# ScalarE's copies one group later in a tile, and the second half of masks and placements moved behind the second and third group

## The diff under test

For tiles behind the first, VectorE writes the second half of the masks for tile t+2 after the second group instead of at the end of the tile, and TensorE places the second half of the keys after the third group instead of at the end. ScalarE copies the turned rows after the second group's scaling instead of the first's, and keeps the two halves of layer 1 after the third and fourth group's scaling instead of the second and third's. TensorE runs `layer1_pooled` after the second group's sum instead of before it. The first tile keeps its order but for the copy of turned rows.

```diff
--- before.py
+++ after.py
@@ -957,12 +957,14 @@
                     for i in range(2):
                         weigh(group(i), t, ALU.is_ge, from_begin, True, i)
                         find_own_places(i, t + 1)
+                    if t + 2 < TILES:
+                        find_places(t + 2, 1)
                     with dve.Fori(2, rounds) as r:
                         weigh(group(r), t, ALU.is_ge, from_begin, True, r)
                     with dve.Fori(rounds, g1 - g0) as r:
                         weigh(group(r), t, ALU.is_ge, from_begin, True)
-                if t + 2 < TILES:
-                    find_places(t + 2, 1)
+                if t == 0:
+                    find_places(2, 1)
                 if t and t + 1 < TILES:
                     layer1_stats(t - 1)
                 if t < TILES - 1:
@@ -1281,13 +1283,13 @@
                                      scale=last_weight[:, 0:1]).then_inc(last_ready, 1)
                 for i in range(GROUPS):
                     scale_rows(g0 + i, t)
-                    if i == 0:
+                    if i == 1:
                         act.wait_ge(turned, t + 1)
                         n = 3 * P if t else 2 * P
                         nc.scalar.activation(both_T[:, 0:n], turn_ps[:, 0:n], ACT.Copy).then_inc(both_kept, 1)
-                    elif t and i < 3:
-                        keep_layer1(t - 1, 4 * i - 4)
-                    elif i == 1:
+                    if t and i >= 2:
+                        keep_layer1(t - 1, 4 * i - 8)
+                    elif i == 1 and t == 0:
                         keep_rows(1)
                 with act.Fori(g0 + GROUPS, g1) as g:
                     scale_rows(g, t)
@@ -1564,17 +1566,19 @@
                 nc.tensor.transpose(turn_ps[:, P:2 * P], own[:, 1, :], ident[:, :]).then_inc(turned, 1)
                 if t + 1 < TILES:
                     place_own(0, t + 1)
-                if t:
-                    layer1_pooled(t - 1)
                 add_rows(g0 + 1, t)
                 if t + 1 < TILES:
                     place_own(1, t + 1)
+                if t:
+                    layer1_pooled(t - 1)
                 if t == 0:
                     place_keys(1, 0)
                     place_keys(1, 1)
                 elif t + 2 < TILES:
                     place_keys(t + 2, 0)
                 add_rows(g0 + 2, t)
+                if t and t + 2 < TILES:
+                    place_keys(t + 2, 1)
                 layer1_own(t, range(0, 4))
                 add_rows(g0 + 3, t)
                 if t == 0:
@@ -1582,8 +1586,8 @@
                 layer1_own(t, range(4, M1))
                 with pe.Fori(g0 + GROUPS, g1) as g:
                     add_rows(g, t)
-                if t + 2 < TILES:
-                    place_keys(t + 2, 1)
+                if t == 0:
+                    place_keys(2, 1)
                 if t == TILES - 1:
                     keep_busy(3)
                 add_end(t)
```

## What the kernel has to compute

```python
items_emb = item_table[items]                       # 2048 x 128
user_emb = user_table[users]                        # 2048 x 128
hist_emb = user_table[history_users]                # 2048 x 100 x 128
scores = jnp.einsum('bhd,bd->bh', hist_emb, user_emb)
user_his_emb = jnp.einsum('bh,bhd->bd', scores, hist_emb)
x = jnp.concatenate([items_emb, user_his_emb, user_emb], axis=1)
x = _dice(_batchnorm(x @ W1 + b1, g1, be1), a1)     # 384 -> 1024
x = _dice(_batchnorm(x @ W2 + b2, g2, be2), a2)     # 1024 -> 512
return x @ W3 + b3
```

## Where the time went without the edit

| | before |
|---|---|
| median of 3 runs | 756.42 us (756.38 to 758.13) |
| the profiled execution | 754.41 us, span 752.6 us |
| granted TensorE clock, mean | 0.841 |
| busy: PE, VectorE, ScalarE, GpSimd | 571.0, 511.5, 344.1, 498.1 us |
| the 432 gathers (L525) | 418.9 us busy, 970 ns each |

### Its profile

One profiled execution on the slowest core, in us unless ns is written; L12 is line 12 of the kernel. 1 busy time (PEld: TensorE's weight loads), 2 busy tenths in 40 slices (PEclk: granted clock), 3 DMA queues, 4 the chain that ended last, 5 costly groups with the idle time before them and its releaser, 6 DMA issues.

```text
span 752.6 us, 13818 instructions
## 1 busy us (share of the span) xinstructions
PE 571.0 (76%) x3161; PEld 455.5 (61%) x3161; DVE 511.5 (68%) x1339; ACT 344.1 (46%) x879; POOL 498.1 (66%) x580
## 2 busy tenths in 40 slices
PE   3475687667767776858676875967748989999998
PEld 3462456445545564637454663755627988888888
DVE  8674747384747565665837566585565799998477
ACT  4032344334434252525343443434526778785276
POOL 7677777777777777777777777777774534800055
PEclk9787597859787888878795986879869999999999
DMA  6412221222211221222121212212221000000000
GB/s 203 120 53 54 52 54 50 53 53 54 53 53 50 53 53 51 53 53 53 50 53 50 53 51 53 53 51 53 54 54 36 1 1 2 0 1 1 0 1 1
DMA packets 17229, 34.51 MB, mean 46 GB/s; under 512 B 8104, under 2 KB 8400, under 8 KB 17168
## 3 DMA queue, kind: packets, MB, share of 16 engines
q0 software_dynamic: 14208, 29.13, 15.2%
q1 hardware_dynamic: 2960, 4.67, 1.9%
HBM read 33.76 MB, written 0.01 MB: 45 GB/s over the span
## 4 chain that ended last, share of the span: by engine, by line
PE 28%; issue 26%; DMA 17%; POOL 13%; DVE 8%; ACT 4%; ACTq 1%; POOLq 1%; DVEq 1%
DMA rows<-in_L_rec_user_table_dram,slot_idx 17%; PE ps L1604 13%; POOL rows L525 13%; PE ps L1528 2%; PE ps L1439 2%; ACT scaled L1253 2%; PE ps L1619 1%; PE ps L1541 1%; PE ps L1561 1%; DVE prod L839 1%; PE ps L1688 1%; PE ps L1508 1%; ACTq L1253 1%; DVE work L845 1%; PE ps L1699 1%
## 5 line engine op out<-in xcount | busy, mean ns | idle before, releaser
L525 POOL DMA_INDIRECT rows<-in_L_rec_user_table_dram,slot_idx x432 | 418.9, 970 | 134.1 <-issue 104.8
L1528 PE MATMUL ps<-scaled,ident 128*128 (+1 forms) x204 | 137.2, 762 | 125.6 <-ACT scaled L1253 125.6
L1253 ACT ACTIVATE scaled<-rows,work (+1 forms) x408 | 130.8, 397 | 136.8 <-DVE work L849 122.2
L839 DVE TENSOR_TENSOR prod<-rows,ps 128x512 f32<-128x512 f32 x122 | 83.4, 684 | 147.7 <-POOLq L532 143.4
L1528 PEld LDWEIGHTS ps<-scaled,ident 128*128 128x128 f32 x204 | 36.9, 226 | 167.6 <-issue 157.1
L1604 PE MATMUL ps<-h,w 128*128 128x256 f32 (+1 forms) x576 | 113.3, 356 | 1.0 <-DVE h L1069 1.0
L1604 PEld LDWEIGHTS ps<-h,w 128*128 128x128 f32 x576 | 99.6, 190 | 12.8 <-issue 1.2
L845 DVE TENSOR_REDUCE work<-prod 128x512 f32 (+1 forms) x122 | 83.6, 685 | 9.7 <-DVE prod L839 0.2
L1439 PEld LDWEIGHTS ps<-wide,h 128*128 128x128 f32 x512 | 74.7, 228 | 14.0 <-issue 14.0
L1439 PE MATMUL ps<-wide,h 128*128 128x104 f32 x512 | 74.3, 309 | 1.1 <-DVE h L716 1.1
L1499 PEld LDWEIGHTS ps<-both_T,w 128*128 128x128 f32 x512 | 62.0, 192 | 13.9 <-issue 13.9
(11 more groups left out here) (234 smaller groups left out, 928.5 us busy)
## 6 DMA issues: line engine op xcount, KB each, us to landing
rows<-in_L_rec_user_table_dram,slot_idx POOLq DMA_INDIRECT x432, 2.5
w<-in_L_rec_W_dram SPq DMA_DIRECT2D x1, 2048.0 KB, 16.3
w<-in_L_rec_W_dram SPq DMA_DIRECT2D x1, 1536.0 KB, 8.3
h<-in_r_history_users_dram SPq DMA_DIRECT2D x2, 400.0 KB, 3.6
wide<-in_L_rec_user_table_dram,own_idx POOLq DMA_INDIRECT x5, 6.3
wide<-in_L_rec_item_table_dram,own_idx POOLq DMA_INDIRECT x5, 6.6
last_row<-in_L_rec_user_table_dram SPq DMA_DIRECT2D x1, 64.0 KB
last_item<-in_L_rec_item_table_dram SPq DMA_DIRECT2D x1, 64.0 KB
```

The costliest lines, as they stand in the source:

```text
L525: nc.gpsimd.indirect_dma_start(rows[:, s, :], None, user_table, bass.IndirectOffsetOnAxis(slot_idx[:, s:s + 1], 0)).then_inc(landed[s], 16)
L839: nc.vector.tensor_tensor(prod[:, :, :], rows[:, at, :], user_now.unsqueeze(1).to_broadcast([P, GROUP, D]), ALU.mult).then_inc(multiplied, 1)
L1253: sc = nc.scalar.activation(to, rows_flat[:, bass.ds(at + j * D, D)], ACT.Copy, scale=score[:, bass.ds(pair + j, 1)])
L1528: mm = nc.tensor.matmul(ps[:, 1, :], ident[:, :], scaled[:, bass.ds(at, GROUP * D)], start=first, stop=False, skip_group_check=True)
```

## A guess before measuring

Where the change acts, GpSimd, issuing gathers one after the other, was taken as the bound. Stream -0.3, wait +1.8 and clock +1.7 gave +3.2 us, 759.6 us (757.9 without the clock's fall); predicted 759.3 us, range 755.9 to 761.2.

## On the chip

Run time stayed within half a per cent, up by 0.38%.

The changed kernel takes 758.69 us (median of 36 runs, 755.6 to 762.11) against 756.16 us before (median of 36, 752.34 to 760.33). The ratio is 1.0038, with a 95% interval of 1.0026 to 1.005: slower by about 2.9 us.

The account below looks back on a forecast made before the run.

Parts of the forecast that it names:

- The size of the wait: Last tile: copies end near 572.7 us, so VectorE's statistics and the fifth group's product, scaling and matmuls come later, +1.8 us.
- The clock: TensorE idles before the last tile's fifth-group matmuls and returns at the low clock, about +1.7 us; a little likelier than not.
- The row from which the prediction took this risk: Earlier tile of the kernel before: TensorE idled 2.83 us and came back at the low clock, 2.07 us per matmul pair.
- The stream of gathers: GpSimd's waits for indices during the gathers: at most 1.4 us to be won by earlier keys, counted as -0.3 us.
- The way to the other side: Clock holds, earlier keys remove 1.4 us of index waits and shift VectorE's mask writes off the gathers: about 756.5 us.

## Looking back

### Why the prediction was right

**The main cause.** In the last tile VectorE computes layer 1's statistics between the fourth and the fifth group, and waits there for ScalarE to have kept all of layer 1. The change puts the last four of these copies behind the fourth group's scaling. With nothing left to gather, what VectorE loses there moves the end. In the profiles the stretch from the last gather's start to the first normalisation, the tail, grew from 10.72 to 13.44 us, and the span of the execution by 2.9 us. Three runs show where it comes from: the kernel before with only the last tile's new order had a tail of 13.58 us and a ratio of 1.0037, against 1.0038 for the whole change; the change with that tile put back had a tail of 11.17 us; and the change with the statistics alone moved behind the last tile's last weighing had 10.43 us, with ScalarE's and TensorE's later order kept.

**The size of the wait.** The prediction had the statistics, and with them the fifth group's product, scaling and sum, 1.8 us later. Measured against the last gather both product and sum came 1.78 us later, and 1.85 to 1.96 us in three other profiles with the same wait. This step was right, and it was read from one timeline: a score at 569.70 us, ScalarE 0.4 us behind it, 1.28 us of scaling, 1.11 us of copies. In the profile after, the scaling begins 0.43 us behind the score's end, and VectorE waits 2.65 us for the copies instead of 0.90.

**The clock.** The prediction gave slightly more than even odds that TensorE, with a gap of 3.8 us instead of 0.91, would come back at its lower level of 1.2 GHz and lose 1.7 us. The gap was 3.63 us. The clock did fall, but later than thought, and the size was too large: 0.94 us. The eight matmuls of the fifth group's sum, which the prediction doubled, still ran at the full clock (granted 1.00; 1.16 us, as before), and only the matmuls behind them slowed down (granted 0.50; 1.55 for 1.07 us, 2.41 for 2.05 us). The Trainium skill, TensorE: Matmul & The Clock Gate, section "What's actually happening", has a hardware monitor set the clock by how busy TensorE has been recently; the profile agrees, since behind 0.91 us of idling the clock held and behind 3.63 us it fell. But the same 3.63 us do not always cost: in a second execution of the same kernel the clock stayed at 1.00 behind them. With twelve idle matmuls in the gap it stayed up as well, and the tail was 0.85 us shorter; after that second execution one such profile does not show that the matmuls did it. So the term is one of some executions only, 0.94 and 1.01 us in two of three profiles.

The row from which the prediction took this risk did not bear it. It had read that an earlier tile of the kernel before idled 2.83 us, from 526.7 to 529.5 us, and came back at the lower clock. The granted clock there had fallen before that idle stretch, while TensorE was at work behind a shorter idle stretch of 1.83 us (window in us, its length, PE busy and matmuls, granted clock, DMA share, GB/s):

```profile
525.00:526.00 1.00, 0.55 (x2) 1.00 0.27 66
526.00:527.00 1.00, 0.69 (x2) 0.66 0.06 12
527.00:529.00 2.00, 0.00 (x0) 0.50 0.23 59
```

**The stream of gathers.** The prediction gave at most 1.4 us to win and counted 0.3 us. It won nothing that can be measured: GpSimd's real waits for indices are 1.4 us after as before, and with masks and placements alone the ratio was 1.0004 (0.9983 to 1.0026). The way to the other side that the prediction named, earlier mask writes that miss the gathers, did not come either: with them the gathers were lengthened by 10.7 us in the profile of the change and by 13.1 us with masks and placements alone, against 11.3 us before. Behind the first tiles the keys were kept 2.5 to 5.0 us before VectorE needed them, where it had been 1.0 us at most. That time turned into other waits: ScalarE, which had waited 60.5 us in all between 100 and 540 us for the placed keys, now waits 44.1 us for VectorE's score before it scales the tile's end. VectorE in turn waits for the group to arrive (129.0 us in all, 121.4 before). A gather that nothing lengthens starts 1.25 us behind the one before it, earlier keys or not.

**What came right by luck.** The prediction's sum was +3.2 us (759.6 us) with the fall of the clock and 757.9 us without, and it stated 759.3 us; measured were +2.9 us by the ratio and 758.69 us. The clock term was 0.8 us too large where the clock fell, and nothing had been put in for the ordinary tiles, where something may be lost. That the total came so close is partly that these two lie on opposite sides.

**What stays open.** The totals do not add up as cleanly as the tails. The change with the last tile put back measured 1.003 (1.0012 to 1.0049), and with the statistics moved 1.0022 (1.0003 to 1.004). That is 1.9 and 2.2 us in the medians, of which their tails explain 0.45 us and nothing. It points at one to two microseconds lost in the ordinary tiles. But such a loss and a tail longer by 2.0 to 2.7 us would come to about 4 us, where 2.9 us (2.0 to 3.8 by the interval) were measured. Masks and placements alone, and the copies alone, measured 1.0004 each on another chip. On that chip the change's median lies 2.3 and 3.3 us above theirs, with a tail longer by 1.5 and 2.0 us. Either the runs of the kernel before beside the first two were a little fast, or the two edits cost something together that neither costs alone; no run separates these. The candidate for such a cost is described below: gathers that VectorE's mask writes lengthen, by 9.2 to 11.3 us in three profiles with the old masks and by 10.7 to 13.1 us in six with the new ones. The ranges overlap, and the longest, 13.1 us, belongs to a kernel with a ratio of 1.0004. A loss in the ordinary tiles is not shown, and it is not needed for the measured 2.9 us.

### What to carry to other kernels

When work is moved by a slot in every iteration, cost the last iteration by itself: in the others a stream hides the wait, in the last one the same wait moves the end. Look for an engine that sits between groups on a condition over the whole tile (here the statistics' wait for all the copies), and for the piece that comes behind it. A distance from the last event of the bounding engine (here from 10.72 to 13.44 us) shows in one profile what totals that scatter by some microseconds need dozens of runs for. Take it in a second execution too: here it was 12.70 us, since the clock had held. And before an idle stretch is blamed for a low clock, look in the granted clock whether the fall came behind it or ahead of it.

### What the runs showed of the hardware

VectorE writes two kinds of masks. Those of 128x640 elements, which place each person's own rows, lengthen the gathers that GpSimd issues; the larger ones of 128x1024, which place the keys, do not. A tile's start after the change:

```profile
401.78 1.22 DVE L716 SCALAR_TENSOR_TENSOR h<-ps,col_no 128x1024 f32<-128x1024 f32 x1
402.65 0.94 POOL L525 DMA_INDIRECT rows<-in_L_rec_user_table_dram,slot_idx  x1 [0.30 <-issue]
...
405.08 0.82 DVE L724 SCALAR_TENSOR_TENSOR wide<-own_rank,col_no 128x640 f32<-128x640 f32 x1
405.15 1.57 POOL L525 DMA_INDIRECT rows<-in_L_rec_user_table_dram,slot_idx  x1 [0.30 <-DMA rows<-in_L_rec_user_table_dram,slot_idx]
...
408.19 0.82 DVE L724 SCALAR_TENSOR_TENSOR work<-own_rank,col_no 128x640 f32<-128x640 f32 x1
408.27 1.55 POOL L525 DMA_INDIRECT rows<-in_L_rec_user_table_dram,slot_idx  x1 [0.30 <-issue]
```

A gather that begins inside the 0.82 us write takes 1.57 or 1.55 us instead of 0.94; the one inside the 1.22 us write takes 0.94. It is so in the whole profile: of 23 gathers that began inside a 128x640 write 21 took over 1.0 us, of 30 inside a 128x1024 write none. The smaller write reads both its inputs (`own_rank`, `col_no`) from SBUF, the larger one has one of its inputs in PSUM (`ps`). The Trainium skill, GPSIMD Engine Reference, section "Key points", says that GpSimd shares its SBUF interfaces with VectorE, with contention where VectorE's instruction has two SBUF inputs; the trace agrees, with 0.6 us for a gather that is hit. No run changes the place of the input alone, so that this is what sets the two writes apart is a reading. How much is lost depends on where the write falls between two gathers. Before the change, a gather that began 0.28 us into such a write took 1.35 us, one that began 0.57 us into it took 1.06 us, and one that began 0.16 us ahead of it, at 527.81 us, took its usual 0.94 us. With the earlier keys the tile's first write stands 4.55 us behind VectorE's first instruction of the tile in most tiles, where it had been 4.5 to 6.7 us before.
